# Row maxima of a shared-key attention moved into the stacked score contraction

### What is the reference?

```python
# stage A, per batch; q is the layer norm of x, k = v = the context
qp = (q @ Wq + bq).reshape(b, s, 16, 16).transpose(0, 2, 1, 3)
kp = k @ Wk + bk                                  # (b, 256, 16), shared by all heads
vp = v @ Wv + bv
attn = softmax(einsum('bhqd,bkd->bhqk', qp, kp))
out = einsum('bhqk,bkd->bhqd', attn, vp)          # heads joined, then @ Wo + bo
# stage C, the same with mk, mv from the context row nearest to each query:
idx = argmax(einsum('bld,bmd->blm', q @ Wq.T, kv)); mem = kv[idx]
mk, mv = split(mem @ Wkv.T)
```

### What does the change do?

The negated maximum becomes two float32r parts (high, low) instead of three bfloat16 ones. TensorE turns them to 16 rows, ScalarE copies these to SBUF, a DMA stores them in DRAM, and two more DMAs bring them back as rows 48 and 49 of the stacked queries. The stationary keys get ones in these two rows, so one matmul of 50 rows computes score minus maximum, and the second matmul of each transposed slot is gone. The transposed slots come four slots (two `x` items) later: t12 to t15 of batch i are computed in step i+1. Rows of the stack are interleaved by column (d, k) instead of by part, the high half of the queries is written to DRAM twice, and eight loads per batch (of two heads' 48 rows) stand where twelve were. The orders of all engines are new, and the DMA queue has one of its own. The weights and the bias of the keys are laid out anew once per stage.

```diff
 PAIR_PE = {
-    "A": "x0 v1- x1 p0 T1- x2 NM1- p1 x3 p2 x4 OT- x5 v0 x6 NM0 T0 x7 PR-",
-    "C": "x0 p0 NM1- x1 p1 x2 p2 x3 v1- x4 p4 p3 x5 T1- p5 v0 x6 OT- T0 x7 PR- NM0",
+    "A": "p0 x0 NM1- x1 p1 x2 v1- x3 T1- x4 p2 x5 OT- NM0 x6 PR- v0 x7 T0",
+    "C": "p0 x0 p1 x1 NM1- p2 v1- x2 p4 x3 x4 p3 T1- x5 p5 v0 x6 NM0 OT- x7 T0 PR-",
 }
 PAIR_ACT = {
-    "A": "t0 v1- t1 t2 p0 t3 t4 NM1- p1 t5 t6 t7 p2 t8 t9 OT- t10 t11 v0 t12 NM0 t13 t14 t15",
-    "C": "t0 p0 t1 NM1- t2 p1 t3 t4 t5 t6 v1- t7 t8 p4 p3 t9 p5 t10 t11 v0 t12 t13 OT- t14 t15 NM0",
+    "A": "p0 t12- NM1- t13- t14- t15- p1 t0 t1 v1- t2 t3 t4 t5 p2 t6 OT- t7 NM0 t8 v0 t9 t10 t11",
+    "C": "p0 t12- p1 t13- t14- t15- NM1- t0 v1- t1 t2 t3 p4 t4 p3 t5 t6 t7 p5 v0 t8 NM0 t9 OT- t10 t11",
 }
 PAIR_DVE = {
-    "A": "s0 s1 s2 s3 T1- s4 N s5 s6 s7 s8 s9 p2 s10 s11 s12 s13 T0 s14 s15 PR-",
-    "C": "s0 s1 N s2 s3 s4 s5 s6 p2 s7 s8 s9 T1- p5 s10 s11 s12 s13 T0 s14 s15 PR-",
+    "A": "s0 s1 s2 s3 s4 s5 s6 T1- s7 s8 s9 p2 s10 s11 s12 s13 N PR- s14 s15 T0",
+    "C": "s0 s1 s2 s3 p2 s4 s5 s6 s7 s8 T1- s9 p5 s10 s11 s12 N s13 s14 T0 s15 PR-",
 }
 PAIR_POOL = {
-    "A": "split bias stationary neg_max0 keys neg_max1 ones",
-    "C": "ones split neg_max0 stationary keys neg_max1",
+    "A": "split bias ones stationary neg_max0 keys neg_max1",
+    "C": "ones split stationary neg_max0 keys neg_max1",
 }
+PAIR_SP = "NM1- q3- load1- ctx store q0 NM0 q1 load0 q2"
...
@@ sync: the DMA queue
-                    sp.dma_start(self.q_rows[n], QS[:, n].bitcast(F32)).then_inc(q_out, 16)
+                    sp.dma_start(self.q_rows[n][:, 0:2], QS[:, n].bitcast(F32)).then_inc(rows_out, 16)
+                    sp.dma_start(self.q_rows[n][:, 2], QS[:, n, 0].bitcast(F32)).then_inc(rows_out, 16)
+                    sp.wait_ge(rows_out, done)
+                def stack(s, quarter):
...
+                    if known(b, 2):
+                        sp.wait_ge(st_ready, 4 * (8 * (j - 1) + (4 * n + quarter + 1)))
+                    heads = self.q_rows[n].rearrange("(e h d) k m s -> e m (d k) h s", e=2, h=4)
+                    for e in range(2):
+                        sp.dma_start(QST[64 * e:64 * e + 3 * DK, n, 4 * m + 2 * pair:4 * m + 2 * pair + 2].bitcast(F32),
+                                     heads[e, m, :, 2 * pair:2 * pair + 2]).then_inc(q_in[m], 16)
+                def max_store(s, x):
+                    m = int(x[2])
+                    freed(sp, s, x)
+                    sp.dma_start(self.nm_rows[m], NMT[:, m]).then_inc(rows_out, 16)
+                def max_load(s, m, done):
...
+                    sp.wait_ge(rows_out, done)
+                    rows = self.nm_rows[m].rearrange("(e k h) s -> e k h s", e=2, k=2)
                     for e in range(2):
...
+                        first = 64 * e + 3 * DK
+                        sp.dma_start(QST[first:first + 2, n, 4 * m:4 * m + 4].bitcast(F32), rows[e]).then_inc(nm_in, 16)
@@ gpsimd
-                    g.tensor_copy(KB[:, n], KA[:, n]).then_inc(kb_ready, 1)
+                    g.tensor_scalar(KB[:, n], KA[:, n].bitcast(F32), self.STACK[:, 3:4], 1.0, ALU.add, ALU.mult).then_inc(kb_ready, 1)
...
-                    g.tensor_copy(rows[:, :, :, 0], whole).then_inc(nm_step, 1)
+                    g.tensor_copy(high, NM[:, m]).then_inc(nm_step, 1)
                     pool.wait_ge(nm_step, done + 1)
-                    g.tensor_tensor(rest, whole, rows[:, :, :, 0], ALU.subtract).then_inc(nm_step, 1)
-                    pool.wait_ge(nm_step, done + 2)
                     hold(10 + m)
-                    g.tensor_copy(rows[:, :, :, 1], rest).then_inc(nm_step, 1)
-                    pool.wait_ge(nm_step, done + 3)
-                    g.tensor_tensor(rows[:, :, :, 2], rest, rows[:, :, :, 1], ALU.subtract).then_inc(nm_step, 1)
+                    g.tensor_tensor(low, NM[:, m], high.bitcast(F32), ALU.subtract).then_inc(nm_step, 1)
@@ scalar
-                        if known(b, 2):
-                            act.wait_ge(st_ready, 16 * (b - 1))
-                        s_.activation(NMT[:, n, m], w_bank_b[f][:, 0:512], ACT.Copy).then_inc(free[f], 1)
+                        if known(b, 1):
+                            act.wait_ge(nm_in, 64 * (b - 1) + (32 * m + 32))
+                        s_.activation(NMT[:, m], w_bank[f][0:16, 0:S], ACT.Copy).then_inc(free[f], 1)
@@ tensor
                 def scores_t(s, u):
...
+                    if u % 8 == 0:
+                        pe.wait_ge(nm_in, 64 * b + (32 * m + 32))
...
-                    rows = slice(64 * e, 64 * e + 3 * DK)
-                    mm(st_bank[bank(n, u)], KB[rows, n, c * P:(c + 1) * P], QST[rows, n, 4 * m + 2 * h:4 * m + 2 * h + 2].rearrange("p h q -> p (h q)"),
-                       start=True, stop=False, skip_group_check=True)
+                    rows = slice(64 * e, 64 * e + 3 * DK + 2)
+                    first = 4 * m + 2 * pair
+                    mm(st_bank[bank(n, u)], KB[rows, n, c * P:(c + 1) * P], QST[rows, n, first:first + 2].rearrange("p h q -> p (h q)"),
+                       start=True, stop=True, skip_group_check=True).then_inc(st_ready, 1)
                     yield
-                    if u == 0:
-                        freed(pe, at(s, -1), "NM0")
-                    if u == 8:
-                        freed(pe, s, "NM1-")
-                    rows = slice(64 * e, 64 * e + 64)
-                    mm(st_bank[bank(n, u)], self.SEL2[rows, h], NMT[rows, n, m],
-                       start=False, stop=True, skip_group_check=True).then_inc(st_ready, 1)
-                    yield
...
-                        for u in range(4):
-                            t_ = tr(w_bank_b[f][:, u * P:(u + 1) * P], NMS[:, m, u, :], self.IDB[:])
+                        for t in range(2):
+                            t_ = tr(w_bank[f][0:16, t * P:(t + 1) * P], NMP[:, m, t].rearrange("p e k h -> p (e k h)").bitcast(F32), self.IDF[:])
```

More of the change, by code:

```diff
@@ L81, in build @@
             self.SEL = sb("max_row_select", [P, P], BF16)
-            self.SEL2 = sb("max_row_select2", [P, 2, P], BF16)
-            self.STACK = sb("stack_marks", [P, 5])
-            self.q_rows = [nc.dram_tensor(f"q_high_low{n}", (P, 2, 2, S), F32, kind="Internal").ap() for n in range(2)]
+            self.STACK = sb("stack_marks", [P, 4])
+            self.q_rows = [nc.dram_tensor(f"q_high_low{n}", (P, 3, 2, S), F32, kind="Internal").ap() for n in range(2)]
+            self.nm_rows = [nc.dram_tensor(f"neg_max_rows{m}", (16, S), F32, kind="Internal").ap() for m in range(2)]
+            self.bk_rows = nc.dram_tensor("k_bias_rows", (DK, 3, 1), F32, kind="Internal").ap()
             self.PS = c.enter_context(nc.psum_tensor("psum", [P, 8, 512], F32))
@@ L117, in _ @@
                 sp.dma_start(G[:, 2:4], a["g_ffn"][None, :].broadcast_to((P, 2))).then_inc(gates_in, 16)
+                sp.wait_ge(gates_in, 32)
+                sp.dma_start(self.bk_rows, a["A_part_bias"][0:DK, 2:3][:, None, :].broadcast_to((DK, 3, 1))).then_inc(gates_in, 16)
+                sp.wait_ge(gates_in, 48)
             @block.gpsimd
@@ L150, in _ @@
                 groups = self.IDF[:].rearrange("p (r c) -> p r c", r=2)
-                for k, (first, n) in enumerate(((2 * DK, DK), (0, 2 * DK), (0, 3), (32, 3))):
-                    nc.vector.tensor_reduce(self.STACK[:, k:k + 1], groups[:, :, first:first + n], AX.XY, ALU.add).then_inc(marks, 1)
-                dve.wait_ge(marks, 7)
+                stacked = groups[:, :, 0:3 * DK]
+                lows = stacked.rearrange("p r (d k) -> p r d k", k=3)[:, :, :, 2]
+                for k, columns in enumerate((lows, stacked)):
+                    nc.vector.tensor_reduce(self.STACK[:, k:k + 1], columns, AX.XY, ALU.add).then_inc(marks, 1)
+                nc.vector.tensor_reduce(self.STACK[:, 3:4], groups[:, :, 3 * DK:3 * DK + 2], AX.XY, ALU.add).then_inc(marks, 1)
+                dve.wait_ge(marks, 6)
                 nc.vector.tensor_copy(self.SEL[:], MARK[:].broadcast_to((P, P))).then_inc(marks, 1)
[L155 to L158, removed]
+                nc.vector.tensor_tensor(self.STACK[:, 1:2], self.STACK[:, 1:2], self.STACK[:, 0:1], ALU.subtract).then_inc(marks, 1)
+                dve.wait_ge(marks, 8)
+                nc.vector.tensor_tensor(self.STACK[:, 2:3], self.STACK[:, 0:1], self.STACK[:, 1:2], ALU.subtract).then_inc(marks, 1)
+                dve.wait_ge(marks, 9)
     def norm_params(self, eps, rms_eps, raw=False):
@@ L229, in mqa @@
             CTX = sb("ctx", [P, 2, DC, S])
+            WKV = sb("wkv_by_row", [P, DC, KVW])
             PB = sb("part_bias", [P, 3])
+            PBK = sb("k_bias", [P, 1])
             FB = sb("free_bias", [P, D + DK])
@@ L243, in mqa @@
             VP = sb("v_ones", [P, 2, 2, 32])
[L244 to L247, removed]
+            NM = sb("neg_max", [P, 2, 2, 2, 4])
+            NMP = sb("neg_max_parts", [P, 2, 2, 2, 2, 4], F32R)
+            NMT = sb("neg_max_t", [16, 2, S])
```

(173 more changed lines are left out.)

4 lines of the change are left out of this document (removed).

### Where does the old version spend its time?

One profiled execution on the slowest core, in us unless ns is written; L12 is line 12 of the kernel. 1 busy time (PEld: TensorE's weight loads), 2 busy tenths in 40 slices (PEclk: granted clock), 3 DMA queues, 4 the chain that ended last, 5 costly groups with the idle time before them and its releaser, 6 DMA issues. The chain is left out here.

```text
span 4080.8 us, 80798 instructions
## 1 busy us (share of the span) xinstructions
PE 3747.1 (92%) x25962; PEld 2690.2 (66%) x25962; DVE 2370.0 (58%) x5373; ACT 1969.4 (48%) x3548; POOL 996.0 (24%) x2672
## 2 busy tenths in 40 slices
PE   5999998566689999999799999998999999999999
PEld 3666664344456666665466666665888888888888
DVE  5777766899757777776466666664433333333333
ACT  2666665688635555555355555554322222322322
POOL 2444442000022332222455555553000000000000
PEclk8999999788879999999799999998999999999999
DMA  4222222000012222211000000002100000000000
GB/s 140 83 82 83 77 84 65 1 0 0 12 60 62 67 66 65 65 62 45 10 22 21 18 18 21 21 21 91 32 16 20 27 15 17 29 15 15 31 16 16
DMA packets 150008, 164.20 MB, mean 40 GB/s; under 512 B 18192, under 2 KB 139024, under 8 KB 149904
## 3 DMA queue, kind: packets, MB, share of 16 engines
q1 hardware_dynamic: 149904, 162.85, 12.5%
HBM read 104.06 MB, written 58.72 MB: 40 GB/s over the span
## 5 line engine op out<-in xcount | busy, mean ns | idle before, releaser
L711 DVE TENSOR_REDUCE a_neg_max<-psum 128x2 f32<-128x512 f32 x512 | 332.1, 686 | 150.5 <-PE psum L858 147.8
L711 DVE TENSOR_REDUCE c_neg_max<-psum 128x2 f32<-128x512 f32 x512 | 328.9, 685 | 104.6 <-PE psum L858 103.7
L1395 DVE TENSOR_REDUCE d_neg_max<-psum 128x2 f32<-128x256 f32 (+1 forms) x512 | 261.3, 553 | 200.8 <-PE psum L1534 198.7
L1296 ACT ACTIVATE d_exps<-psum 128x512 f32<-128x512 f32 (+1 forms) x512 | 223.3, 488 | 229.7 <-PE psum L1561 228.2
L612 ACT ACTIVATE a_exps<-psum 128x512 f32<-128x512 f32 x512 | 285.2, 600 | 85.7 <-PE psum L881 81.5
L612 ACT ACTIVATE c_exps<-psum 128x512 f32<-128x512 f32 x512 | 284.5, 599 | 85.7 <-PE psum L881 85.4
L2486 PE MATMUL psum<-e_hidden_l,e_e_l_high 128*128 128x512 f32 x1024 | 321.0, 395 | 0.8 <-POOL e_e_l_low L2248 0.8
L2427 DVE SCALAR_TENSOR_TENSOR e_y<-psum,wts,e_y 128x192 f32<-128x192 f32 x256 | 107.0, 418 | 246.6 <-PE psum L2505 246.6
L2486 PEld LDWEIGHTS psum<-e_hidden_l,e_e_l_high 128*128 128x128 f32 x1024 | 192.9, 188 | 46.1 <-POOL e_e_l_low L2248 1.2
L2392 DVE CAST e_hidden_l<-e_hidden_f 128x512 fp32r<-128x512 f32 x160 | 71.2, 445 | 236.4 <-ACT e_hidden_f L2290 236.4
L1534 PE MATMUL psum<-d_k_by_parity,d_q_high_low 32*128 32x256 f32 (+1 forms) x1536 | 207.7, 374 | 0.0
(11 more groups left out here) (385 smaller groups left out, 9488.4 us busy)
## 6 DMA issues: line engine op xcount, KB each, us to landing
a_q_stacked<-q_high_low SPq DMA_DIRECT2D x384, 64.0 KB, 2.3
c_q_stacked<-q_high_low SPq DMA_DIRECT2D x384, 64.0 KB, 2.3
q_high_low<-a_q_high_low SPq DMA_DIRECT2D x32, 512.0 KB, 2.7
q_high_low<-c_q_high_low SPq DMA_DIRECT2D x32, 512.0 KB, 2.7
x_all<-in_x_dram SPq DMA_DIRECT2D x4, 2048.0 KB, 15.8
a_ctx<-in_ctx_t_dram SPq DMA_DIRECT2D x32, 256.0 KB, 2.8
c_ctx<-in_ctx_t_dram SPq DMA_DIRECT2D x32, 256.0 KB, 2.8
x_rows<-d_x SPq DMA_DIRECT2D x32, 256.0 KB, 2.2
```

The costliest lines, as they stand in the source:

```text
L711: v.tensor_reduce(NM[:, h % 2, :, 2 * e + h // 2, m], sc_bank[bank(n, u)].rearrange("p (t k) -> p t k", t=2), AX.X, ALU.max, negate=True). ...
L1296: s_.activation(EX[:, 4 * m + r, cols], st_bank[bank(n, t)][:, 0:256 if k else 512], ACT.Exp).then_inc(exp_done, 1)
L1395: v.tensor_reduce(NM[:, :, t, r, m], sc_bank[bank(n, u)][:, 0:512 if t else 256].rearrange("p (e k) -> p e k", e=2), AX.X, ALU.max, negate ...
```

### How long did it take before?

| what | us |
|---|---|
| median of three executions | 4078.7 |
| the profiled execution | 4082.63, span 4080.8 |
| TensorE busy over the span | 3747.1 (92%) |
| VectorE busy | 2370.0 (58%) |
| ScalarE busy | 1969.4 (48%) |
| GpSimd busy | 996.0 (24%) |

### What was expected?

TensorE was taken to set the pace in both stages. The sum 118 + 10 - 16 - 10 - 10, about 92 us less, gave 3985 us, 8 times in 10 between 3925 and 4045 us.

### Did it help?

The kernel now needs 4.2% more time.

The changed kernel takes 4250.35 us (median of four executions, 4243.14 to 4250.52) against 4078.73 us: 1.0415 times as long, 95% interval 1.0397 to 1.0433. It is slower by 172 us where 94 us less were forecast (3985 us; the terms of the forecast's sum add up to 92). The profiled execution took 4250.52 us, its span is 4248.7 us.

A forecast was written before the change was run, and what follows sets the result against it.

The forecast's parts named there:

- the trip of the maxima through DRAM: Both stages: maxima go out to DRAM and back, two transfers of at least 2.3 us each, expected to be mostly hidden.
- The way to a slower kernel that the forecast named: Round trip to DRAM exposed once a batch: 294 us against 128 saved, ending near 4245 us; slower given 0.10.
- the second matmuls: Transposed slots, both stages: 512 pairs leave TensorE's queue, 118 us at 0.23 us each, 169 us at 0.33.
- The longer starts of the two stages: Start of each stage, with its chain of transfers: longer, costing about 10 us together.
- VectorE, which was to pass 80%: VectorE, at 70 to 72% busy before, was expected above 80%, making some further waits likely.
- the waits for score slots' banks: Further waits at the three-bank rings, likely with VectorE above 80%, costing about 10 us.
- the wait for GpSimd: Stage A, transpose of the maxima's second half: TensorE may wait for VectorE and GpSimd, half a microsecond a batch, 16 us.
- Fewer transposes of the maxima: Fewer transposes of the maxima on TensorE may give some 10 us more.

### Why was the prediction wrong?

- **The main cause of the slowdown is that the context load of stage C comes too late.** The new order of the DMA queue puts it behind the trip of the row maxima to DRAM, and the new order of TensorE draws the matmuls that read it forward to the same point of the step. TensorE waited for it in 30 of the 32 batches, 200.6 us in all, 6.88 us in the batch of the timeline. With that load made the first item of the queue in stage C, and nothing else, the kernel took 3974.5 us instead of 4250.4; with it held back in the kernel before, that one took 4202.3 us instead of 4077.3.
- **The wait costs a third more than its own length.** Behind it TensorE's granted clock is 0.50 instead of 1.00. In the batch of the timeline the eight matmuls behind the wait take 3.68 us to their follower's start instead of 1.90 without it, the 16 of the item after them 2.56 instead of 1.85. So one wait costs 6.88 + 1.78 + 0.71 = 9.37 us, and the mean period fell by 30.67 - 21.30 = 9.37 when the wait was taken away. The Trainium skill ("TensorE: Matmul & The Clock Gate", HAM oscillation) tells of a kernel that pays the transition of the clock at every tile because each tile waits for a transfer. The trace agrees: in each of the 26 batches of stage C's loop the eight matmuls behind the wait take 3.75 us, with the load in time 1.97.
- **The step that failed** is the one that said the trip of the maxima through DRAM is mostly hidden and went on from there. For the maxima's own readers it was true: TensorE's weight loads wait for them 4.0 us in 450 us of stage A, and 10.1 us in 500 us of stage C once the context load is in time. But the queue works its list in order and each item waits for its own release (147.6 us in 500 us of stage C for the copy of the transposed maxima), so the trip held up a load that TensorE never waits for once it stands first in the queue. The forecast asked when each new transfer is read, and never what stands behind it in the queue and when that is read. The sum had no term for it; it was worth 276 us, by the kernel's time (4250.4 to 3974.5) and by stage C from its first to its last exponential (944.5 to 668.3). On the mechanism the Trainium skill ("DMA: Bandwidth & Descriptors", Anatomy of one DMA — SWDGE (gpsimd) path) says that semaphore waits are served by the issuing sequencer before a transfer is dispatched, not by the DMA engines. The trace agrees for this queue of SyncE: in the 3.90 us from the last work of TensorE to the issue of the late load the DMA engines were 18% busy.
- **The way to a slower kernel that the forecast named, with 4245 us, met the measured 4250 us by chance.** It let a round trip of the maxima be exposed in each batch of both stages, 64 x 4.6 us. In fact stage A got faster, and in stage C another transfer was waited for, for longer, and with the clock's price on top.
- **The gain was sized nearly right in total, in part by luck.** 118 us were expected for the second matmuls, 0.23 us for each of 512 pairs of them, and 92 us in all. With the late load mended the kernel is 103 us faster than before. A pair did give 0.23 us, but the gain lies otherwise than forecast: stage C gains 24.31 - 21.30 = 3.01 us a batch, stage A 19.31 - 18.30 = 1.01, where the pairs are 8 x 0.23 = 1.84 us in either. In C the new orders also take TensorE's idle share from 3.8 to 1.2%, 0.7 us; the last half microsecond was not taken apart. The longer starts of the two stages, put at 10 us, cost 11 with the late load mended; VectorE, which was to pass 80%, stays at 74 to 76%, and the waits for score slots' banks, also put at 10 us, show as 5.0 us in 500 us of stage C.
- **Stage A gave less because TensorE now waits there.** Its idle share goes from 0 to 2.5%, 0.46 us a batch. Most of that is the wait for GpSimd before the transposes of the maxima's second half, which the forecast put at half a microsecond: they start 0.84 us after the plain scores ahead of them, where a follower usually starts after 0.33. With these transposes moved one item on, the period was 18.43 us instead of 18.30, and ScalarE was waited for instead. The other 0.4 us that stage A falls short of the pairs' 1.84 were not taken apart in full.
- **Fewer transposes of the maxima gave nothing back** where 10 us were expected. In front of the query projection the four bfloat16 transposes of before take 0.23 us to their follower's start (408.71 to 408.94), and two float32 ones to 16 rows take 0.23 as well where they stand there (409.76 to 409.99, with the transposes one item later). In front of a score item it is 0.31 us, with two (406.86 to 407.17) as with four (1460.56 to 1460.87, stage C before); the new order of stage A puts score items there.

### What carries over to other kernels?

When transfers that wait are added to a queue that issues in order, list every transfer behind them with the time its reader needs it; loads whose data and buffer are ready go first. And price a wait of TensorE by what follows too: here 6.9 us of it cost 9.4, since the granted clock of the matmuls behind it was 0.50.

### What did the runs show of the hardware that was not expected?

With a wait of 3.05 us a batch in the kernel before, the granted clock of a stretch of stage C was 0.90, and each batch took 0.81 us more than the wait. Behind early waits of this length the eight matmuls still took 1.97 us (3.26 us of wait), behind later ones up to 3.75 (3.01 us of wait). And the fourth layer, which no change touched, is not always the same: in the profiled execution with the context load first (3982 us) its weighted sums ran from 2787.6 to 3976.4 us, 1188.8 us, against 1168.7 before and in the changed kernel, and 1178.6 with the maxima later as well. TensorE there has eight gaps of up to 2.4 us in a stretch of 600 us, 13.7 us in all, in which it waits for nothing that the profile shows; the kernel before shows none in such a stretch. Of the four executions two took 3967 to 3968 us and two 3981 to 3982; that this is the same thing was not looked at.
